# Column attention's values in alternating pieces, and alibi shares turned by transposes

## What was changed

In the column stage the tile of gated values becomes two, which alternate. TensorE's attention and output product are cut into halves that can be placed one by one, and the order within a tile is new: attend piece, values piece, half an output product, values piece, attend piece, gates piece, half an output product, gates piece, two attend pieces. VectorE's order follows: first gating, both emptyings of the ring, second gating, addition of the output, last two gatings. The wait of the gating for the output product is one tile looser. In the alibi stage the spreading of the shares is a transpose instead of a product with the identity.

```diff
--- before.py
+++ after.py
@@ -452,7 +452,7 @@
         xs = sb("xs", [P, 2, PAIRS, P])
         v = sb("v", [P, 2, PAIRS, 2, HD])
         gT = sb("gT", [P, 2, 2, PAIRS, 2, P])
-        ogT = sb("ogT", [P, 2, W, P])
+        ogT = sb("ogT", [P, 2, 2, W, P])
         ring_ps = ps("ring_ps", [P, 2, 2 * HD])
         oT_ps, y_ps = ps("oT_ps", [P, 2, W, P]), ps("y_ps", [P, W, D])
         fetched, v_filled, v_a, v_d = map(sem, ("fetched", "v_filled", "v_a", "v_d"))
@@ -467,15 +467,15 @@
                     wait_reuse(dve, turned, (n - 1) * 4)
                     nc.vector.tensor_copy(v[:, p, 2 * i:2 * i + 2, 1, :], ring_ps[:, 1, :].rearrange("p (q c) -> p q c", q=2)).then_inc(v_d, 1)
 
-                def gate(u, n, p):
-                    dve.wait_ge(g_done, 2 * n + u + 1)
-                    for half in range(2):
-                        dve.wait_ge(turned, 4 * n + 2 * u + half + 1)
-                        if half == 0:
-                            wait_reuse(dve, y_ready, n)
-                        here = slice(half * 4, half * 4 + 4)
-                        nc.vector.tensor_tensor(ogT[:, u, here, :], oT_ps[:, u, here, :],
-                                                gT[:, p, u, 2 * half:2 * half + 2, :, :].rearrange("p q r s -> p (q r) s"), ALU.mult).then_inc(gated, 1)
+                def gate(u, half, n, p):
+                    if half == 0:
+                        dve.wait_ge(g_done, 2 * n + u + 1)
+                    dve.wait_ge(turned, 4 * n + 2 * u + half + 1)
+                    if u == 0 and half == 0:
+                        wait_reuse(dve, y_ready, n - 1)
+                    here = slice(half * 4, half * 4 + 4)
+                    nc.vector.tensor_tensor(ogT[:, p, u, here, :], oT_ps[:, u, here, :],
+                                            gT[:, p, u, 2 * half:2 * half + 2, :, :].rearrange("p q r s -> p (q r) s"), ALU.mult).then_inc(gated, 1)
 
                 def output(n):
                     dve.wait_ge(y_ready, n + 1)
@@ -483,15 +483,18 @@
                     nc.vector.tensor_tensor(x, x, y_ps[:, :, :], ALU.add).then_inc(y_used, 1)
 
                 def slot(_, n, p):
+                    if inside(n):
+                        gate(0, 0, n, p)
                     if inside(n + 1):
                         empty(0, n + 1, 1 - p)
+                        empty(1, n + 1, 1 - p)
+                    if inside(n):
+                        gate(0, 1, n, p)
                     if inside(n - 1):
                         output(n - 1)
-                    if inside(n + 1):
-                        empty(1, n + 1, 1 - p)
-                    if inside(n):
-                        gate(0, n, p)
-                        gate(1, n, p)
+                    if inside(n):
+                        gate(1, 0, n, p)
+                        gate(1, 1, n, p)
 
                 sweep_wide(dve, slot, 1)
 
@@ -568,41 +571,48 @@
                         ins = nc.tensor.matmul(ring_ps[:, r, :], S["A_wg"][half, u * P:(u + 1) * P], xs[half, p, :, :], start=True, stop=True)
                     ins.then_inc(g_filled, 1)
 
-                def attend(u, n, p):
-                    if u == 0:
+                def attend(u, half, n, p):
+                    if u == 0 and half == 0:
                         pe.wait_ge(v_a, 2 * n + 2)
                         pe.wait_ge(v_d, 2 * n + 2)
-                    for half in range(2):
-                        wait_reuse(pe, gated, 4 * n + 2 * u + half - 3)
-                        for g in range(half * 4, half * 4 + 4):
-                            for j in range(4):
-                                head = 4 * u + j
-                                ins = nc.tensor.matmul(oT_ps[j * CH:(j + 1) * CH, u, g, :], v[:, p, g // 2, g % 2, head * CH:(head + 1) * CH],
-                                                       attT[:, head, :], start=True, stop=True)
-                        ins.then_inc(turned, 1)
-
-                def output(n):
-                    pe.wait_ge(gated, 4 * n + 4)
-                    wait_reuse(pe, y_used, n)
-                    for g in range(W):
+                    wait_reuse(pe, gated, 4 * n + 2 * u + half - 3)
+                    for g in range(half * 4, half * 4 + 4):
+                        for j in range(4):
+                            head = 4 * u + j
+                            ins = nc.tensor.matmul(oT_ps[j * CH:(j + 1) * CH, u, g, :], v[:, p, g // 2, g % 2, head * CH:(head + 1) * CH],
+                                                   attT[:, head, :], start=True, stop=True)
+                    ins.then_inc(turned, 1)
+
+                def output(half, n, p):
+                    if half == 0:
+                        pe.wait_ge(gated, 4 * n + 4)
+                        wait_reuse(pe, y_used, n)
+                    for g in range(half * 4, half * 4 + 4):
                         for u in range(2):
-                            ins = nc.tensor.matmul(y_ps[:, g, :], ogT[:, u, g, :], S["A_wo"][:, u, :], start=(u == 0), stop=(u == 1))
-                    ins.then_inc(y_ready, 1)
+                            ins = nc.tensor.matmul(y_ps[:, g, :], ogT[:, p, u, g, :], S["A_wo"][:, u, :], start=(u == 0), stop=(u == 1))
+                    if half == 1:
+                        ins.then_inc(y_ready, 1)
 
                 def slot(_, n, p):
                     if inside(n):
-                        attend(0, n, p)
+                        attend(0, 0, n, p)
                     if inside(n + 1):
                         values(0, n + 1, 1 - p)
+                    if inside(n - 1):
+                        output(0, n - 1, 1 - p)
+                    if inside(n + 1):
                         values(1, n + 1, 1 - p)
-                    if inside(n - 1):
-                        output(n - 1)
+                    if inside(n):
+                        attend(0, 1, n, p)
                     if inside(n + 1):
                         gates(0, n + 1, 1 - p)
-                    if inside(n):
-                        attend(1, n, p)
+                    if inside(n - 1):
+                        output(1, n - 1, 1 - p)
                     if inside(n + 1):
                         gates(1, n + 1, 1 - p)
+                    if inside(n):
+                        attend(1, 0, n, p)
+                        attend(1, 1, n, p)
 
                 sweep_wide(pe, slot, 1)
 
@@ -1374,8 +1384,7 @@
                     pe.wait_ge(widened, m + 1)
                     for r in range(2):
                         for u in range(2):
-                            ins = nc.tensor.matmul(eT_ps[:, 2 * r + u, :], wide[:, r, u, :, :].rearrange("p j c -> p (j c)"),
-                                                   ident[:, :], start=True, stop=True)
+                            ins = nc.tensor.transpose(eT_ps[:, 2 * r + u, :], wide[:, r, u, :, :].rearrange("p j c -> p (j c)"), ident[:, :])
                     ins.then_inc(spread, 1)
 
                 def front(w, i, n, p):
```

## The computation

```python
# column attention, first block, for each of the 128 sequences: softmax weights are shared over the rows
v = m @ Wv                       # 8 heads of 32
g = sigmoid(m @ Wg + bg)
o = attention_weights @ v        # along the other axis
h = h + (g * o) @ Wo + bo
# alibi attention, second block: per head
e = exp(q @ k.T * scale + alibi - top)
o = (e @ v) / e.sum(-1)
h = h + o @ Wo + bo
```

## Baseline

| | |
|---|---|
| median of 3 runs | 4969.39 us (4961.38 to 4970.34) |
| profiled execution, time and span | 4980.0 us, 4978.2 us |
| TensorE busy over the span | 4152.3 us (83%) |
| VectorE, ScalarE, GpSimd busy | 3307.1, 2877.8, 2539.2 us |
| column values stage, 300 to 400 us | TensorE 81.95, VectorE 30.19, ScalarE 23.37 us busy, granted clock 0.95 |
| alibi stage, 1200 to 1400 us | TensorE 168.74, VectorE 142.32, ScalarE 126.04 us busy, granted clock 0.98 |

### One profiled run, no edit

The page is one execution under the profiler, slowest core; times in us unless marked ns, Lnnn a source line. Parts: engine busy times, 40 slices in busy tenths (PEclk is TensorE's granted clock), DMA queues, the critical chain, the costliest instruction groups (busy, mean ns, idle before and its releaser), DMA issues. The chain is left out here.

```text
span 4978.2 us, 82280 instructions
## 1 busy us (share of the span) xinstructions
PE 4152.3 (83%) x27290; PEld 1981.6 (40%) x27290; DVE 3307.1 (66%) x4287; ACT 2877.8 (58%) x4538; POOL 2539.2 (51%) x2197
## 2 busy tenths in 40 slices
PE   5788788788888799877688898888888888987797
PEld 3466322255555322355433333333333333333232
DVE  3422666576776677565478888888888888877332
ACT  2322455466666444334477777777777777775354
POOL 7511000055555211134478888888888888887100
PEclk9999899899999899888789999999999999998899
DMA  3000100000000000000023333333333333333001
GB/s 78 14 1 0 32 0 0 4 2 2 2 2 2 1 0 0 0 0 0 18 108 132 128 135 129 128 128 129 126 128 131 133 128 136 125 130 111 0 0 34
DMA packets 79234, 293.31 MB, mean 59 GB/s; under 512 B 37386, under 2 KB 41876, under 8 KB 46100
## 3 DMA queue, kind: packets, MB, share of 16 engines
q1 hardware_dynamic: 74900, 286.16, 16.2%
q0 software_dynamic: 4096, 4.20, 0.4%
HBM read 284.04 MB, written 6.29 MB: 58 GB/s over the span
## 5 line engine op out<-in xcount | busy, mean ns | idle before, releaser
L2328 POOL TENSOR_TENSOR G_state<-G_state,G_c_wide 128x512 f32<-128x512 f32 x1024 | 1293.5, 1280 | 388.0 <-DVE G_state L2239 377.0
L2239 DVE TENSOR_TENSOR_SCAN G_state<-G_decay_ps,G_drive 128x512 f32<-128x512 f32 x1024 | 1200.3, 1206 | 138.4 <-ACT G_decay_ps L2417 137.8
L2568 PE MATMUL G_y_ps<-G_state,ident 128*128 128x512 f32 x2048 | 1106.8, 648 | 17.7 <-DVE G_mixed L2222 17.2
L2429 ACT COPY G_drive<-G_drive_ps 128x512 f32<-128x512 f32 x1024 | 597.8, 584 | 192.6 <-PE G_drive_ps L2558 110.4
L2568 PEld LDWEIGHTS G_y_ps<-G_state,ident 128*128 128x128 f32 x2048 | 351.1, 198 | 468.5 <-issue 340.2
L2558 PE MATMUL G_drive_ps<-G_diag,G_duT 32*128 32x256 f32 x4096 | 323.0, 433 | 163.9 <-ACT G_drive L2429 163.0
L2417 ACT ACTIVATE G_decay_ps<-G_dt,G_af 128x508 f32<-128x508 f32 x512 | 351.6, 687 | 117.1 <-DVE G_state L2239 87.5
L2417 ACT ACTIVATE G_decay_ps<-G_dt,G_ab 128x508 f32<-128x508 f32 x512 | 354.4, 692 | 71.9 <-DVE G_state L2239 71.9
L2558 PEld LDWEIGHTS G_drive_ps<-G_diag,G_duT 32*128 32x128 f32 x4096 | 200.0, 199 | 377.4 <-ACT G_drive L2429 359.3
L1216 POOL TENSOR_TENSOR C_e<-C_e 128x512 f32<-128x512 f32 x128 | 162.6, 1270 | 288.2 <-ACT C_e L1276 288.0
L859 DVE TENSOR_TENSOR L0m_hid<-L0m_hid,L0m_cw_ps 128x1024 f32<-128x1024 f32 x128 | 156.1, 1220 | 138.1 <-PE L0m_cw_ps L998 109.3
(11 more groups left out here) (437 smaller groups left out, 8154.1 us busy)
## 6 DMA issues: line engine op xcount, KB each, us to landing
G_c_wide<-G_c_rows SPq DMA_DIRECT2D x256, 1024.0 KB, 4.7
h<-in_positions_dram SPq DMA_DIRECT2D x1, 4096.0 KB, 13.2
out_dram<-h SPq DMA_DIRECT2D x1, 4096.0 KB, 20.7
As_rows<-in_L_tok_W_dram,A_ids POOLq DMA_INDIRECT x128, 2.5
G_c_rows<-G_low SPq DMA_DIRECT2D x64, 32.0 KB, 4.4
L_ffn_w<-in_L_ffn_W_dram SPq DMA_DIRECT2D x6, 256.0 KB
C_alibi<-in_alibi_dram SPq DMA_DIRECT2D x1, 464.0 KB, 3.1
H_w<-in_L_ffn_W_dram SPq DMA_DIRECT2D x2, 128.0 KB
```

The costliest lines, as they stand in the source:

```text
L2239: nc.vector.tensor_tensor_scan(state[:, slot % RING, :], decay_ps[:, slot % 2, :, :].rearrange("p g t -> p (g t)"), drive[:, slot // HALF ...
L2328: nc.gpsimd.tensor_tensor(here, here, c_wide[:, slot // QUAD % 2, slot % QUAD, :], ALU.mult).then_inc(weighted, 1)
L2429: nc.scalar.copy(dst, src).then_inc(drive_copied, 1)
L2568: nc.tensor.matmul(y_ps[:, :], ident[:, :], state[:, slot % RING, :], start=(s == 0), stop=(s == NST - 1)).then_inc(summed, 1)
```

## Forecast, written ahead of the run

The prediction took both changed places, the column and alibi stages, to be bound by TensorE. From 4969 us it took 33 us for the column stage and 28 us for the alibi stage, giving 4908 us, range 4892 to 4940 us.

## On the chip

Faster: a run takes 1.3% less time than it did.

The changed kernel takes 4903.8 us, the median of 4 runs (4892.69 to 4906.61), against 4969.86 us before (4 runs); the ratio is 0.9868 with a 95% interval of 0.9854 to 0.9881. The forecast was 4908 us. The profiled execution of after has a span of 4891.0 us, 87 us less than that of before; the medians differ by 66 us, so the traces are compared by stage and not by their ends.

A forecast was written before the change was run, and what follows sets the result against it.

The forecast's parts named there:

- The two waits of TensorE in the column stage: Column stage: TensorE waits for VectorE to empty the ring before second values and first gates pieces; 33 of 37 us back.
- One of its reasons: Column stage: output product halves or half attends placed before the ring's reuse last 1 to 2 us, longer than the waits.
- The second gated tile: Column stage: lets the output product sit behind the next tile's first gating; no size of its own given.
- The transposes: Alibi stage: spreading shares by four transposes takes 0.66 instead of 1.16 us a step; 32 us off, 28 taken.
- a longer wait for ScalarE's copies: Alibi stage, between the turns: may take part of the 32 us, so 28 was taken.
- strongest way to the other side: Column waits only move and TensorE's exchange with ScalarE sets the alibi step; nothing comes back, about 4980 us.
- the wait for the gatings of the last tile: Column stage: a new place to which TensorE's waits might move, 1.3 us a tile.

## Review

### Why the prediction was right, and where its sizes were off

The outcome was a gain of 66 us, 4969.86 to 4903.8 us, where 4908 us was forecast. The main cause is the order of work in the column stage, and the larger part of it is VectorE's order: with the reordered column stage alone the kernel took 4926.99 us beside 4969.22 us, a gain of 42 us (interval of the ratio 0.9899 to 0.9934), and its column stage 204.3 us instead of 250.2 us; with only the transposes the gain was 21.5 us (0.9936 to 0.9970). VectorE's order is the exchange by which it empties the ring ahead of adding the output; alone it gave 31.6 of the 42 us. That the sum came out within 5 us is in part luck: the forecast gave the column stage 33 us and the transposes 28, and the first was 9 us too low and the second 6.5 us too high.

**The two waits of TensorE in the column stage.** The forecast took them as the whole of what that stage could give, 37 us, and expected 33. Idle time of TensorE in the stage fell from 44.7 to 9.0 us, 35.7 us, so the size of this step held. Each tile now takes 11.87 us with no idle time in it. One of its reasons did not hold. It set pieces of 1 to 2 us against waits of 1.0 and 1.6 us, but what now stands ahead of the first gates piece, where the 1.6 us wait was, is half an attend of 1.08 us. It is enough because VectorE now empties the ring before it adds the output, which the forecast named as well: with that exchange alone the 1.6 us wait was gone from all but the first tiles, with no piece moved.

**The clock, which the forecast left out.** It took TensorE's busy time in the stage as fixed. It fell from 205.4 to 195.5 us with the same instructions. In the kernel before, the granted clock dropped from 1.00 to 0.50, the lower of its two levels (1.2 and 2.4 GHz), behind the 1.6 us wait of 6 tiles in 14, and an attend (64 records of attention products) of 1.95 us then took 3.3 to 3.6 us. This 9.9 us is the term of the sum that was missing; 35.7 + 9.9 is the 45.6 us by which the stage shrank. The row that told it stood in the trace of before: tiles of the same work, with the same waits, that took 14.4 and 16.1 us, and a granted clock of 0.95 over 100 us of the stage. Which wait the drops go with was tested from both sides. With the longer wait alone removed, by one exchange in VectorE's order, there was no drop left in the tiles, although a 1.0 us wait stood in every one, and the kernel gained 31.6 us (4937.60 us). One drop stayed behind the last tile, after a wait of 1.3 us: the last output product took 5.92 us instead of 3.79. With the shorter wait covered instead and the longer one left, drops came in 13 tiles of 14, TensorE's busy time in the stage's gates and attends rose by 21.8 us, and the kernel was slower than before (4982.43 us beside 4976.26 us, ratio 1.0003 to 1.0026). Why the drops became more frequent there, with TensorE busier between them, is open; no run separates the length of the wait from what stands around it.

The Trainium skill, "TensorE: Matmul & The Clock Gate", section "A second HAM failure mode: psum-queue depth-cycling", reports of a bf16 kernel that short idle spells between groups of matmuls, which repeat in each iteration, make the clock swing between its two levels, and that throughput then suffers from the swings. The trace of before agrees, in fp32: 1.6 us of idle time for a buffer in PSUM in every tile, and behind it a mean granted clock of 0.53 to 0.57 in the attends of 6 tiles. But spells that repeat are not enough by themselves: with 1.0 us of idle time in every tile and nothing more, the clock stayed at 1.00 in the tiles.

**The second gated tile.** The forecast said that it lets the output product sit behind the next tile's first gating, as a part of how the gain comes about. It is not needed. With the new order and a single tile the kernel took 4925.78 us and the stage 206.0 us, within 2 us of the two-tile form (204.3): VectorE ended its last gating 1.1 us before the output product that reads it. The halved output product, which stands between the two values pieces, covers only the shorter wait; half an attend put there in the kernel before covered it too, but for a new wait of 0.36 us a tile for ScalarE. The longer wait was VectorE standing in an addition that itself waited for the output product, while the ring that it should have emptied next was full.

**The transposes.** The forecast was 0.50 us in each of 64 steps, 32 us, of which 28 would stay. The work shrank by 74.1 - 42.0 = 32.1 us, and the stage by 26.6 us in the changed kernel, 26.1 us with the transposes alone (traces with the old spreading differ among themselves by 3.7 us in this stage). The price was right. What it had wrong is where the rest went: it named a longer wait for ScalarE's copies, and these waits hardly moved, from 72.3 to 73.3 us ahead of the turns and from 21.3 to 21.4 us ahead of the spreading. Instead TensorE came sooner to the first filling of the queries in each tile, which waits for VectorE's addition to h in the same ring; that wait grew from 1.8 to 9.8 us in the changed kernel, and to 8.3 us with the transposes alone. With the transposes alone and this addition moved ahead of the second shift (the taking and subtracting of row maxima for the second half of the same step) the wait was gone and the stage another 10.2 us shorter (629.6 to 619.4 us), so that loss was a matter of order.

The Trainium skill, "Perfetto Trace Analysis", section "Transposes", advises a real transpose where a product with the identity stands, since it skips the arithmetic. Here it had one record for each instruction instead of two, and four of them took 0.66 us instead of 1.16 us.

**What the forecast's strongest way to the other side assumed did not happen.** No new wait of TensorE repeats in the tiles; the wait for the gatings of the last tile, which the forecast put at 1.3 us a tile, stands once in the stage, at its end (1.3 us before, 0.8 us after). The alibi step was not held by the exchange between TensorE and ScalarE. The scan, a later stage with unchanged code, was 15 us shorter in the profiled execution of the changed kernel; nothing ties this to the change. Its length lay between 2052.7 and 2070.0 us over the eight traces of this study, and TensorE's same 8062 records took 1831.4 us in it at a mean granted clock of 0.95 before and 1804.5 us at 0.96 after. The profiled execution of before was 10 us above its median and that of after 11 us below, which is why the two spans differ by 87 us and the medians by 66 us.

### What to carry to other kernels

When an engine waits for a buffer to be emptied, look at what the emptying engine stands in: if it waits there for work that comes later on the first engine, one exchange in its order can be most of the gain (here 31.6 of 42 us) before anything is split or doubled. Compare the durations of equal groups of matmuls in neighbouring tiles; if some are nearly twice as long, the clock is part of the price of a wait, and half a repair can cost more than it gives. When work on the limiting engine shrinks, look for the wait that it now reaches sooner.

### What the runs showed of the hardware

Behind a wait of 1.6 us in a tile of 14.4 us, with TensorE busy in the rest but for another 1.0 us, the granted clock fell to 0.50, and 64 records that take 1.95 us took 3.3 to 3.6 us. It fell in 6 of 14 tiles in the kernel before, in 13 of 14 when the 1.0 us wait was covered all but 0.36 us, and in no tile when only the 1.0 us wait was left. A single wait of 1.3 us ahead of the last output product was followed by a fall too, with 4.70 to 5.92 us for a product of 3.79 us; a wait of 0.8 us there was not.

The clock rose while TensorE did nothing but transposes. In the swap of axes behind the column stage of the changed kernel, 64 transposes of 128x128 in fp32 without a gap, the granted clock was 0.50 in the first 2 us, 0.65 in the next 2 and 1.00 from then on:

```profile
450.40:452.40 2.00, 2.00 (x10) 2.00 (x11) 0.00 (x0) 0.59 (x1) 0.00 (x0) 0.50 0.00 0
...
456.40:458.40 2.00, 2.00 (x16) 2.00 (x16) 1.34 (x2) 0.89 (x2) 0.00 (x0) 1.00 0.00 0
```
